# Four-layer transformer kernel: low halves on VectorE, half-array weight products around the row weights' trip, output bias in the loop, key mask in the expert units

**Profiler page.** How to read it: one execution, slowest core, us unless ns; L and a number is a source line. 1 busy time by engine, 2 the same in 40 slices (tenths; PEclk the granted TensorE clock), 3 DMA queues, 4 the chain that set the end, 5 groups by cost and what they waited for, 6 DMA issues and landing times. The chain is left out here.

```text
span 1346.9 us, 22203 instructions
## 1 busy us (share of the span) xinstructions
PE 1203.6 (89%) x7996; PEld 1043.8 (77%) x7998; DVE 921.5 (68%) x2488; ACT 737.7 (55%) x1830; POOL 494.3 (37%) x666
## 2 busy tenths in 40 slices
PE   2788579999689999799999998999996799999998
PEld 1566347888578778689888998988895688888887
DVE  7699783444667877788778888877885644444444
ACT  1488343333278888557765656776555333333332
POOL 3455342222156455344643344464333122222221
PEclk8899778999889999999999999999998899999999
DMA  7000011222021000000100010000001223333331
GB/s 302 1 2 2 1 53 44 79 79 67 0 81 40 1 1 1 1 33 1 40 4 30 1 40 32 1 1 1 1 1 32 90 95 109 110 110 110 109 110 59
DMA packets 18940, 63.26 MB, mean 47 GB/s; under 512 B 2888, under 2 KB 4488, under 8 KB 17168
## 3 DMA queue, kind: packets, MB, share of 16 engines
q1 hardware_dynamic: 18832, 61.85, 12.9%
HBM read 60.63 MB, written 1.21 MB: 46 GB/s over the span
## 5 line engine op out<-in xcount | busy, mean ns | idle before, releaser
L1014 POOL TENSOR_TENSOR f_w_lo<-f_stage,f_w_hi 128x768 fp32r<-128x768 f32 x49 | 90.7, 1852 | 319.8 <-ACT f_w_hi L1040 319.8
L1494 POOL TENSOR_TENSOR ga_prob<-ga_prob,ga_rinv 128x128 f32<-128x128 f32 (+1 forms) x256 | 120.2, 506 | 178.1 <-DVE ga_rinv L1638 178.1
L1174 DVE TENSOR_TENSOR f_silu_weighted<-bank,f_wb 128x512 f32<-128x512 f32 x96 | 66.4, 691 | 136.4 <-ACT bank L1070 130.6
L84 PE MATMUL bank<-f_h_hi,f_w_hi 128*128 128x512 f32 x392 | 155.5, 397 | 0.0
L86 PE MATMUL bank<-f_h_hi,f_w_lo 128*128 128x512 f32 x392 | 155.4, 397 | 0.0
L85 PE MATMUL bank<-f_h_lo,f_w_hi 128*128 128x512 f32 x392 | 154.6, 394 | 0.0
L1078 ACT ACTIVATE f_act_hi<-bank 128x512 fp32r<-128x512 f32 x98 | 58.6, 598 | 162.2 <-DVE bank L1178 162.2
L1180 DVE TENSOR_TENSOR f_act_lo<-bank,f_act_hi 128x512 fp32r<-128x512 f32 x98 | 67.7, 691 | 72.6 <-ACT f_act_hi L1078 72.6
L1559 ACT ACTIVATE ga_prob<-ga_prob,ga_nmax 128x128 f32<-128x128 f32 (+1 forms) x256 | 112.6, 446 | 1.5 <-DVE ga_nmax L91 1.5
L84 PE MATMUL bank<-f_w_hi,f_act_hi 128*128 128x256 f32 x392 | 110.9, 283 | 2.7 <-DVE f_act_lo L1180 2.7
L86 PE MATMUL bank<-f_w_hi,f_act_lo 128*128 128x256 f32 x392 | 111.3, 284 | 0.0
(11 more groups left out here) (338 smaller groups left out, 3810.6 us busy)
## 6 DMA issues: line engine op xcount, KB each, us to landing
f_wb<-f_w_rows SPq DMA_DIRECT2D x40, 512.0 KB, 4.0
f_stage<-in_f_weights SPq DMA_DIRECT2D x49, 384.0 KB, 3.1
ga_stage_w<-in_ga_w SPq DMA_DIRECT2D x4, 1280.0 KB, 5.5
ga_stage_wo<-in_ga_wo SPq DMA_DIRECT2D x4, 1024.0 KB, 4.8
la_wo<-in_la_wo SPq DMA_DIRECT2D x1, 2048.0 KB, 15.7
x<-in_x SPq DMA_DIRECT2D x1, 1024.0 KB, 5.0
la_ctxT<-in_ctxT SPq DMA_DIRECT2D x1, 1024.0 KB, 7.1
qa_mask<-in_mask SPq DMA_DIRECT2D x1, 1024.0 KB, 10.8
```

The source lines that it names most:

```text
L84: pe.matmul(out, ah, bh, start=start, stop=False, skip_group_check=True)
L1014: pool.tensor_tensor(w_lo[j][:], stage[j][:], w_hi[j][:].bitcast(F32), ALU.subtract).then_inc(s_lo, 1)
L1174: dve.tensor_tensor(sgw[:], GATE[c][:], wb[r % NWB][:, c * CH:(c + 1) * CH], ALU.mult).then_inc(s_sgw, 1)
L1494: pool.tensor_tensor(prob[:, h, cols], prob[:, h, cols], rinv[:, h, t:t + 1].broadcast_to([P, cols.stop - cols.start]), ALU.mult).then_inc ...
```

**Timings so far.**

| what | value |
|---|---|
| median of three runs | 1348.36 us |
| TensorE busy | 1203.6 us, 89% |
| VectorE busy | 921.5 us, 68% |
| ScalarE busy | 737.7 us, 55% |
| GpSimd busy | 494.3 us, 37% |
| mean granted TensorE clock | 0.957 of full speed |
| preparation of the quantised attention | 0 to 51.0 us, TensorE busy 18.7 |
| its loop | 51.0 to 148.5 us, TensorE busy 85.2 |
| its output part | 148.5 to 167.7 us, TensorE busy 5.5 |
| first experts up to the first down projection | 167.7 to 221.5 us, TensorE busy 40.9 |
| residual addition of 128x1024 on VectorE in the output part (L673) | 1.23 us |

**Computes.**

```
x = x + L0_xattn(layernorm(x), ctx, mask)   # 16 heads of 16; q and o projections in 8-bit steps
x = x + L0_ffn(layernorm(x))                # 8 experts of 256, weights per row and expert
x = x + L1_xattn(layernorm(x), ctx, seg)    # 16 heads, latent keys of 64, key window of 9
x = x + L1_ffn(x)                           # grouped attention, then 32 experts, top 8, one shared

# L0_xattn
q = w8a8(x, wq, bq);  k, v = ctx @ wk.T + bk, ctx @ wv.T + bv
o = w8a8(softmax(q k^T / 4 + mask) v, wo, bo)     # bo is the output bias
# L1_xattn
good = (k_ids <= seg) & (k_ids >= seg - 8)        # the key mask ("bias" in the kernel)
scores = where(good, scores, -1e30)
q_nope . k_nope  uses W_uq (per head 96x128) and W_uk (64x128)
out @ W_o        uses W_uv (64x128 per head) and W_o (128x256 per head)
```

**Change tried.** Quantised attention: VectorE instead of GpSimd subtracts for the low halves of the key and value weights and of the context, after the normalisation. The diagonals of the weights' scales are computed in the middle of the weight quantisation (`scaled`). The quantised rows are transposed before the weights, into banks 6 and 7, and the last two of the eight key and value tiles come behind the query products. GpSimd adds the output bias in 16 pieces in the loop instead of in one operation in the output part (the pieces cover tiles 0 to 3, two halves each).

```
             def gpsimd: (preparation)
                 norm.gpsimd_rstd(pool)
-                pool.wait_ge(s_hi, 1)
-                pool.tensor_tensor(wkv_lo[:], wkvT[:], wkv_hi[:].bitcast(F32), ALU.subtract).then_inc(s_lo, 1)
-                for c in range(2): ... pool.tensor_tensor(c_lo ...)
             def vector:
                 norm.vector_normalise(dve)
                 dve.wait_ge(norm.s_xn, NT)
+                dve.wait_ge(s_hi, 1)
+                dve.tensor_tensor(wkv_lo[:], wkvT[:], wkv_hi[:].bitcast(F32), ALU.subtract).then_inc(s_lo, 1)
+                for c in range(2): ... dve.tensor_tensor(c_lo ...)
                 xquant.run(dve, norm.xn[:])
...
-                wquant.run(dve, wq_wo[:])
-                (four diagonals)
+                wquant.run(dve, wq_wo[:], diagonals)
+                kv_bias(range(0, 4))
                 (mask clamp)
-                (kv bias of all eight tiles)
+                kv_bias(range(4, 6))
                 (eight tiles of queries scaled)
+                kv_bias(range(6, NT))
             def tensor:
                 keys_values(range(0, 4))
+                turn_rows(pe, xquant, s_xTp, bank[6:8])
                 (row sums of the scales, weights transposed)
-                keys_values(range(4, NT))
-                turn_rows(pe, xquant, s_xTp)
+                keys_values(range(4, 6))
                 (query products of eight tiles)
+                keys_values(range(6, NT))
...
+            def out_bias(pool, n):
+                t, cols = n // 2, slice(n % 2 * P, (n % 2 + 1) * P)
+                pool.tensor_tensor(x[:, t, cols], x[:, t, cols], bias_rows[:, 3, cols], ALU.add).then_inc(s_xb, 1)
                 (loop, gpsimd)
                 for n in range(1, GROUPS):
                     parts(pool, n + 1)
                     values(pool, n)
+                    out_bias(pool, n)
...
-                pool.tensor_tensor(x[:], x[:], bias_rows[:, 3, :].unsqueeze(1).broadcast_to([P, NT, D]),
-                                   ALU.add).then_inc(s_add, 1)
```

```
     def tensor_latent(self, pe):
-        for c in range(2):
-            for k in range(KD):
-                pe.matmul(self.bank(c)[0:KVC, :], self.w_kvc[:, k, :], self.ctxT[:, k, c * 512:(c + 1) * 512], ...)
+        for k in range(KD):
+            for c in range(2):
+                pe.matmul(self.bank(0)[c * KVC:(c + 1) * KVC, :], self.w_kvc[:, k, :], self.ctxT[:, k, c * 512:(c + 1) * 512], ...)
     def tensor_keys(self, pe):   # two halves of the rows in turn, 64 rows each
+                pe.matmul(self.bank(2 + c)[:, q * FW:(q + 1) * FW], self.kvcT[rows, tokens(q)], self.key_w[rows, :], ...)
     def tensor_products(self, pe, which):
-                        pe.matmul(self.bank(n)[:, j * D:(j + 1) * D], self.uvT2[:, h, :], self.wo[:, h, :], start=i == 0, stop=i == 1)
+                        pe.matmul(self.bank(n)[i * KVC:(i + 1) * KVC, j * D:(j + 1) * D], self.uvT[:, h, :],
+                                  self.wo[:, h, :], start=True, stop=True)
     def scalar_products(self, act):
             act.wait_ge(self.s_p, n + 1)
-            (exact copy, then hi)
+            if n < 4: (exact copy)
             act.activation(hi, src, ACT.Copy, scale=scale).then_inc(self.s_ph, 1)
+    def vector_products(self, dve):
+        for n in range(4, self.PRODUCTS):
+            src, _, hi, lo, _ = self.product(n)
+            dve.wait_ge(self.s_ph, n + 1)
+            dve.tensor_tensor(lo, src, hi.bitcast(F32), ALU.subtract).then_inc(self.s_pv, 1)
     def experts (gpsimd, both layers):
             norm.gpsimd_rstd(pool)
+            pool.wait_ge(norm.s_xn, NT)
             (wr_lo, then w_lo of units 0 and 1)
     def experts (tensor):
             gate_up_part(0, 1, 0, 1)
+            if latent is not None:
+                latent.tensor_products(pe, range(4))
+                pe.wait_ge(latent.s_ph, 2)
             pe.wait_ge(s_weights, 1)
             (row weights transposed, into banks 0 and 1 instead of 2 and 3)
             pe.wait_ge(s_wT, 2)
             if latent is not None:
-                latent.tensor_products(pe)
+                latent.tensor_products(pe, range(4, latent.PRODUCTS))
```

```
-            if latent is not None:
-                latent.vector_bias(dve)
...
+            def unit_and_bias(n):
+                unit(n)
+                if 4 <= n[0] < 4 + NT + 2:
+                    latent.vector_bias(dve, n[0] - 4)
```

More of the change, by code:

```diff
@@ L208, in __init__, with run @@
         self.stepped, self.ready = env.sem(f"{tag}_stepped"), env.sem(f"{tag}_ready")
-    def run(self, dve, rows):
+    def run(self, dve, rows, scaled=None):
         taken = 0
@@ L220, in run @@
             dve.reciprocal(inv, scale).then_inc(self.stepped, 1)
+            if scaled is not None:
+                scaled()
             dve.wait_ge(self.stepped, taken + 3)
@@ L308, in quantised_attention, with kv_bank @@
             block = prep.enter_context(nc.Block())
+            def kv_bank(t):
+                return bank[2 + t if t < 4 else (2, 3, 0, 1)[t - 4]]
             def query_bias(eng, tiles, done):
@@ L360, in _ @@
                 act.activation(bias_rows[:, 0, :], bias_rows[:, 0, :], ACT.Copy, scale=1.0 / math.sqrt(HD0)).then_inc(s_bq, 1)
+                for n in range(2):
+                    act.wait_ge(s_xTp, n + 1)
+                    act.activation(xqT[:, :, n * 512:(n + 1) * 512],
+                                   bank[6 + n][:].bitcast(BF16).rearrange("p (k q) -> p k q", k=KD), ACT.Copy).then_inc(s_xT, 1)
                 act.wait_ge(s_rows, 1)
@@ L366, in _ @@
                                ACT.Copy).then_inc(s_wT, 1)
[L367 to L370, removed]
             @block.vector
@@ L376, in _ @@
                 dve.wait_ge(norm.s_xn, NT)
-                xquant.run(dve, norm.xn[:])
+                dve.wait_ge(s_hi, 1)
+                dve.tensor_tensor(wkv_lo[:], wkvT[:], wkv_hi[:].bitcast(F32), ALU.subtract).then_inc(s_lo, 1)
+                for c in range(2):
+                    cols = slice(c * 512, (c + 1) * 512)
+                    dve.wait_ge(s_hi, 2 + c)
+                    dve.tensor_tensor(c_lo[:, :, cols], ctxT[:, :, cols], c_hi[:, :, cols].bitcast(F32),
+                                      ALU.subtract).then_inc(s_lo, 1)
@@ L378, in _, with diagonals @@
+                xquant.run(dve, norm.xn[:])
+                def diagonals():
+                    dve.wait_ge(env.s_const, 32)
+                    for i in range(4):
+                        dve.tensor_scalar(diag[:, i, :], env.ident[:], wquant.scale[:, i:i + 1], None,
+                                          ALU.mult).then_inc(s_diag, 1)
                 dve.wait_ge(s_win, 16)
-                wquant.run(dve, wq_wo[:])
-                dve.wait_ge(env.s_const, 32)
-                for i in range(4):
-                    dve.tensor_scalar(diag[:, i, :], env.ident[:], wquant.scale[:, i:i + 1], None, ALU.mult).then_inc(s_diag, 1)
+                wquant.run(dve, wq_wo[:], diagonals)
@@ L383, in _, with kv_bias @@
                 dve.wait_ge(s_bin, 16)
+                def kv_bias(tiles):
+                    for t in tiles:
+                        dve.wait_ge(s_kv, t + 1)
+                        dve.tensor_tensor(kv_grp[:, t // 2 * NG0:(t // 2 + 1) * NG0, :, t % 2, :].rearrange("p g a d -> p a g d"),
+                                          kv_bank(t)[:].rearrange("p (a g d) -> p a g d", a=2, g=NG0),
+                                          bias_rows[:, 1:3, :].rearrange("p a (g d) -> p a g d", g=NG0),
+                                          ALU.add).then_inc(s_kvc, 1)
@@ L398, in _ @@
                                              ALU.mult, ALU.mult).then_inc(s_qs, 1)
+                kv_bias(range(6, NT))
+                dve.wait_ge(s_qs, NT)
                 dve.wait_ge(s_qs, NT)
@@ L444, in _ @@
                     last.then_inc(s_q, 1)
+                pe.wait_ge(s_rowc, 2)
+                keys_values(range(6, NT))
         with ExitStack() as loop:
@@ L459, in quantised_attention @@
             s_oc, s_oT, s_done = sem("oT_copied"), sem("o_in_psum"), sem("o_ready")
+            s_xb = sem("output_bias_added")
             block = loop.enter_context(nc.Block())
@@ L478, in _ @@
                 parts(pool, 1)
+                out_bias(pool, 0)
                 for n in range(1, GROUPS):
@@ L481, in _ @@
                     values(pool, n)
+                    out_bias(pool, n)
+                pool.wait_ge(s_xb, GROUPS)
             @block.scalar
@@ L661, in _ @@
                     pool.tensor_tensor(x[:, t, :], x[:, t, :], y[:, t, :], ALU.add).then_inc(s_add, 1)
-                pool.wait_ge(s_add, 5)
+                pool.wait_ge(s_add, 4)
             @block.vector
@@ L705, in __init__ @@
         self.uqT, self.ukT = sb("uqT", [P, H1, QC]), sb("ukT", [P, H1, KVC])
-        self.uvT2, self.wo = sb("uvT2", [P, H1, 2 * KVC]), sb("wo", [P, H1, D])
+        self.uvT, self.wo = sb("uvT", [P, H1, KVC]), sb("wo", [P, H1, D])
```

(98 more changed lines are left out.)

29 lines of the change are left out of this document (10 added, 19 removed).

**Effect.** New time over old: 0.9834, so faster.

The kernel after takes 1325.88 us, the median of four runs (1323.74 to 1326.67), against 1347.93 us before. The ratio is 0.9834, with a 95% interval of 0.982 to 0.9847: 22 us faster. One statement on the change above has to be put right: the 16 pieces of the output bias cover all eight tiles, two halves each, not tiles 0 to 3.

The account below looks back on a forecast made before the run. TensorE is 89% busy, but VectorE's short SBUF work was taken to decide at three stage starts. Terms 8.8 + 3.1 + 4.7 + 7.5 + 3.4 = 27.5 us, less about 1 for contention, gave 1322 us, range 1315 to 1331.

Parts of the forecast that it names:

- The new order of the preparation: Before the first attention loop: row transposes off the path 1.8 us, two key tiles behind the queries 2.7, earlier scale diagonals about 1.4.
- Preparation, 8.8 us forecast: Before the first attention loop: GpSimd's first query bias comes at about 35.5 instead of 44.26, 8.8 us won.
- The end of the collision: Preparation: normalising no longer beside GpSimd's subtractions, which follow on VectorE; quantising starts about 2.9 us earlier.
- Output part, 3.1 us: Output part: the scale operation, ending with GpSimd's bias addition, falls from 3.25 us to 0.17; 3.1 us won.
- First experts, 4.7 us until the row weights leave: First expert stage's start: normalising 6.04 to 2.2 us, half-array keys, no bias ahead of routing; 4.7 us won.
- Behind the trip, 7.5 us: First experts, after row weights leave: latent products before and inside their trip cut the first low half's 8.20 us idle; 7.5 won.
- the usual 0.7: First experts: the wait in us forecast to remain before the first low half, out of 8.20.
- the mask pieces fit VectorE's idle time: Units of the first experts: mask pieces, about 1.1 us a unit, fit into VectorE's idle time.
- Second experts, 3.4 us: Second expert stage's start: with one new wait, normalising falls from 6.81 us to about 3.4; 3.4 us won.
- The feared way to slower: Ten mask steps collide with GpSimd's weight split, 3 us each, loop additions 0.46 each: about 1358 us; slower had chance 0.03.

**Why the prediction was right, and where one term was too large.**

The forecast was 1322 us in a range of 1315 to 1331; 1325.9 was measured, 22 us won where 26.4 were forecast. The main cause was named rightly: VectorE no longer stands still beside GpSimd at the starts of stages. Its three normalisings went from 8.80, 6.04 and 6.81 us to 2.67, 2.68 and 3.26. With GpSimd's new wait alone taken out of the two expert stages the kernel took 1332.7 us, so that one line is worth 6.8 us by the times (6.1 by the ratios to the kernel before); with the output bias back in one operation it took 1328.3 us, and the output part 19.2 us and not 16.06; and with the subtractions back on GpSimd in the preparation the loop began 2.7 to 3.9 us later, though the time (1326.9 us) does not show it. Put back one at a time, these come to some 12 to 14 of the 22 us. The new order of the preparation gave about 5 and the products around the trip of the row weights 4.9, while 3.0 were lost in the units and the attention. What the half arrays and the work that VectorE took from ScalarE and GpSimd gave was not measured apart.

- *Preparation, 8.8 us forecast.* The loop began 9.1 us earlier (51.0 to 41.9). The end of the collision had been put at 2.9 us of it and the new order at 5.9; with the subtractions on GpSimd again the collision came to 2.7 to 3.9, and the new order of tiles, transposes and diagonals kept about 5 (51.0 to 45.8).
- *Output part, 3.1 us.* It went from 19.16 to 16.06 us, and the 16 pieces in the loop cost nothing that can be seen: the loop takes 97.0 us without them and 97.0 to 97.7 with them.
- *First experts, 4.7 us until the row weights leave.* Measured 4.5, but in part by luck, as the balance of more terms than were forecast: the routing began 6.1 us earlier within the stage (24.9 to 18.8 us), and the chain from there to the row weights' store grew by 1.6 (12.7 to 14.3). With all mask operations put back ahead of the routing in the new kernel the row weights left 5.4 us later, though in the old one the mask had held the routing up by only 0.9 us (192.58 against logits at 191.66): a wait that is nearly hidden becomes the bound once its neighbours shrink. Against it, the query-side products, moved ahead, bring GpSimd's subtractions beside the routing chain, 1.3 us on four small operations.
- *Behind the trip, 7.5 us: the step that failed.* VectorE had sat idle 8.20 us ahead of the first low half of the units, until ScalarE was through with the weight products; the forecast had half of the products run before the trip of the row weights and half inside it, and so read all but the usual 0.7 as won. Two things were missed. On half arrays the four output-side products took 3.67 us at the upper level of the clock; but with the others moved ahead, TensorE idled 3.35 us before the transposes of the row weights, the granted clock of the products was at 0.50 (its lower level, 1.2 GHz) for their first 5.1 us, and they took 6.63 us. And VectorE takes their low halves in program order before the first unit, which so began 8.5 us after the row weights left, not after the trip's 5.8. The stretch fell by 4.9 us, from 15.5 to 10.6. With 16 matmuls of zeros in that idle time the products took the 3.67 us, VectorE waited for the trip alone (5.7 us), the stretch took 7.8, and the kernel 1323.1 us: filling the gap, and with it the clock, gave back 2.8 us, about what was missing. With the query-side products put back behind the row weights the stretch took 15.1 us, so moving them ahead is what won nearly all of the 4.9; the kernel then took 1327.6 us, only 1.7 more, since the stretch ahead of the store got 2.7 us shorter.
- *Units: "the mask pieces fit VectorE's idle time".* They do: 0.2 us over the stage, though four of their steps stand still for some 1.6 us each beside GpSimd's weight splits (1.86 to 2.07 us in place of 0.22 and 0.48). But the stretch grew by 1.8 us: behind another gap of TensorE the matmuls that follow the first down projection ran at a granted clock of 0.66, for about 3 us 0.43 us apart and not 0.23. With the mask moved ahead the clock stayed at 1.00 there and the units took 133.8 us, as before. That the clock is the whole of it was not tried by itself. This was not forecast.
- *Second experts, 3.4 us.* Measured 3.6; without GpSimd's wait the normalising is back at its 6.81 us.
- *Attention.* 1.2 us longer in the profiled execution. The same instructions spread over 681.0 to 682.8 us in the kernels measured, so it is left as scatter.

The feared way to slower, ten mask steps at 3 us each and 16 loop pieces in full, put the collisions too high (four of the ten steps stood still, for 1.6 us each) and had the slack wrong: each half unit left VectorE enough room for them.

**What to carry to other kernels.**

A group of VectorE operations whose mean is far above that of the same shape elsewhere, and whose longest is as long as a GpSimd operation beside it, is not slow but waiting: give the two engines turns where the chain is short, and let them meet only where there is slack. When work is moved ahead of a wait, ask which engine it leaves idle there and what runs next on it: a gap of TensorE can be paid by the work behind it. And when a wait behind a long hold is counted as won, look for the next holder in the program order of the engine that waited.

**What the runs showed of the hardware.**

- A VectorE operation between SBUF tiles (`tensor_scalar`, `scalar_tensor_tensor` and `tensor_tensor` here) stood still until a running GpSimd operation had ended, however small it was: 3.25 us for 128x4 beside an addition of 4.50 us, up to 2.465 us for a 128x256 operation of 0.4 us beside subtractions of about 2.4 us. Not every operation did: a `tensor_reduce` of 128x1024 in SBUF took 1.22 us beside that same addition of 4.50 us and 1.21 to 1.22 without it, and of the eight query scalings, whose products come from PSUM, each took 0.473 us, the first ahead of GpSimd's work and the others beside it. The Trainium skill ("SBUF — State Buffer", section "SBUF: two separate sides") says of the port pair that the two engines share that the loser of the lock "fully blocks"; these traces agree for the operations that stood still.
- Matmuls on two half arrays ran side by side: at the upper level of the clock (2.4 GHz) the four output-side products took 3.67 us, 0.86 us apart, where whole-array ones had come 1.72 us apart before; at the lower level (1.2 GHz) they came 1.71 us apart. The Trainium skill ("TensorEngine Tiling (Array Packing)", section "Overview") gives up to 2x for a dimension of at most 64; the trace agrees (1.72 to 0.86 us).
- Two like gaps of TensorE did not cost the same. After 4.8 us with 0.8 us of work in them the granted clock was 0.66 over the next 4.5 us in the kernel after (it fell to the lower level, 1.2 GHz, and rose again), and 1.00 in the kernel with the mask ahead, after 4.1 us with 0.8. Whether the length of the gap or its moment decides was not tried.
